# A two-expert layer run as two passes of 256-row tiles, with the sum made on the way instead of at the end

## What was changed

Rows are kept apart by choice. There are two buffers of routed rows: the first pass's rows carry the residual `x2`, their gate, their slot in the second pass and the normalised row; the second pass's rows carry the normalised row, gate and output row. The tile loop now runs 2 x 72 tiles of 256 rows: the first pass adds `x2` to its gated result and scatters it to `joined`, in the order of the second pass; the second pass loads its part of `joined`, adds its own gated result and scatters to the output. The gated add is one VectorE instruction per 128 rows and replaces ScalarE's scaling; VectorE's small copies of gates and destinations become one minimum. The planes, the stores of `x2` and the final accumulating DMAs go. `x` is held in a ring of 4 groups, the raw expert weights have space of their own and are loaded at the third group of the first half; their transposes stay where they were. The hidden chunk is 128 wide, three times, padded, where it was 114. Eight tile buffers and four lanes of scatters stand where two of each stood. The diff, cut to its core:

```diff
+TOPK = 2
+TW = 256
+GT = TW // P
 TU = 8
+TL = 8
+SL = 4
 EC = 3
-ROW = P + 2
+HC = P
+X2, G1, D1, XN, G2, D2 = 0, P, P + 1, P + 2, 2 * P + 2, 2 * P + 3
+ROW = 2 * P + 4
+ROW1, ROW2 = G2, ROW - XN
+FAR = 1 << 23
+LANES = 4
...
-    TOPK = 2
-    NT = N * TOPK // W + NE
     REGION = N + W
-    XROWS = NE * REGION + NE * W
-    assert out.shape[0] == N + W
-
-    assert REGION % P == 0 and (NE - 1) * (REGION // P) + NB < 2048
+    XROWS = (NE + 1) * REGION
+    NT = N // TW + NE
...
-    routed = nc.dram_tensor("routed", [XROWS, ROW], F32).ap()
-    planes = nc.dram_tensor("planes", [TOPK * N + W, P], F32).ap()
+    routed = [nc.dram_tensor("routed_first", [XROWS, ROW1], F32).ap(), nc.dram_tensor("routed_second", [XROWS, ROW2], F32).ap()]
+    joined = nc.dram_tensor("joined", [XROWS + SL * P, P], F32).ap()
...
-        xres = sb("xres", [P, NB, P])
+        xring = sb("xring", [P, LANES, GB, P])
+        raw = sb("raw", [P, 2 * NE * EC * P + NE * EC * HC])
...
+        def scattered_by(st, off, b):
+
+
+            k = st.par * GT + off * GT + b
+            return out_scattered[k % SL], (st.i * (TU * GT // SL) + k // SL + 1) * 16
...
+            def fill(k, row):
+
+                for to in ([routed[0]], [routed[1], joined])[k]:
+                    width = to.shape[1]
+                    sp.dma_start(to[bass.ds(row, TW), :].rearrange("(r p) c -> p r c", p=P),
+                                 filler[:, 0:width].unsqueeze(1).to_broadcast([P, GT, width])).then_inc(fill_landed[k], 16)
...
+                    for k in range(TOPK):
+                        fill(k, 0)
 
                     sp.wait_ge(expert_zero, 3)
...
-                if st.has(-2):
-
-                    g2 = st.g(-2)
-                    after(sp, x2_ready, g2 + 1)
-                    sp.dma_start(out_v[:, bass.ds(g2 * GB, GB), :], xres[:, bass.ds(g2 * GB, GB), :]).then_inc(x2_stored, 16)
 
             gnn_loop(sp, body)
 
 
 
             sp.wait_ge(fill_row_ready, 1)
-            for e in range(NE):
-                row = sp.value_load(fill_row[0:1, e:e + 1], min_val=0, max_val=NE * REGION - W)
-                sp.dma_start(routed[bass.ds(row, W), :].rearrange("(p r) c -> p r c", p=P), filler[:, :, :]).then_inc(fill_landed, 16)
+            for k in range(TOPK):
+                for e in range(NE):
+                    fill(k, sp.value_load(fill_row[0:1, k, e:e + 1], min_val=0, max_val=XROWS - TW))
             sp.wait_ge(routed_landed, 1)
-            sp.wait_ge(fill_landed, 2 * NE * 16)
+            for k in range(TOPK):
+                sp.wait_ge(fill_landed[k], (NE + 1) * (k + 1) * 16)
             sp.wait_ge(table_ready, 1)
 
-            def load_tile(st):
-                p = st.side(0)
-                after(sp, tileT_ps, st.g(-2) + 1)
-                after(sp, meta_taken, st.g(-2) + 1)
-                row = sp.value_load(tile_row[0:1, bass.ds(st.g(0), 1)], min_val=0, max_val=XROWS - W)
-                sp.dma_start(tile[p], routed[bass.ds(row, W), :].rearrange("(p r) c -> p r c", p=P)).then_inc(tile_landed[p], 16)
-
-            for t in range(2):
-                load_tile(Step(0, t, True, NT))
-            with sp.Fori(1, NT // 2) as i:
-                load_tile(Step(i, 0, False, NT))
-                load_tile(Step(i, 1, False, NT))
+            rows_of = tile_row.rearrange("p k t -> p (k t)")
+
+            def first_row(st, off):
+                return sp.value_load(rows_of[0:1, bass.ds(st.g(off), 1)], min_val=0, max_val=XROWS - TW)
+
+            def tile_body(st):
+                if st.has(0):
+                    l, k = st.lane(0, TL), int(st.second(0))
+                    after_apart(sp, yo_ready, st.g(-TL) + 1)
+                    row = first_row(st, 0)
+                    to, width = (X2, XN)[k], (ROW1, ROW2)[k]
+                    sp.dma_start(tile[l][:, :, to:to + width], routed[k][bass.ds(row, TW), :].rearrange("(r p) c -> p r c", p=P)).then_inc(tile_landed[l], 16)
+                if st.has(-2) and st.second(-2):
+                    if st.bounded and st.g(-2) == NT:
+                        for lane in range(SL):
+                            sp.wait_ge(out_scattered[lane], NT * GT // SL * 16)
+                    l = st.lane(-2, TL)
+                    row = first_row(st, -2)
+                    sp.dma_start(tile[l][:, :, X2:X2 + P], joined[bass.ds(row, TW), :].rearrange("(r p) c -> p r c", p=P)).then_inc(add_landed[l], 16)
+
+            tile_loop(sp, tile_body, 0)
...
                 def scatter(which):
 
                     if st.has(-2):
-                        p = st.side(-2)
+                        p = st.lane(-2, LANES)
                         after_apart(pool, slots_ready, g(-2) + 1)
-                        for c, b in which:
-                            pool.indirect_dma_start(routed, bass.IndirectOffsetOnAxis(ap=slot[p][:, c, b:b + 1], axis=0),
-                                                    rows[p][c][:, b, :], None).then_inc(scattered[p], 16)
+                        for b in which:
+                            for k, (at, width) in enumerate(((X2, ROW1), (XN, ROW2))):
+                                pool.indirect_dma_start(routed[k], bass.IndirectOffsetOnAxis(ap=slot[p][:, b, k:k + 1], axis=0),
+                                                        rows[p][:, b, at:at + width], None).then_inc(scattered[p], 16)
...
-            def scatter_out(st):
-                if st.has(-1):
-                    p = st.side(-1)
-                    if st.has(-2):
-
-                        if st.bounded:
-                            more = GB * 16
-                        else:
-                            more = pool.value_load(tile_apart[0:1, bass.ds(st.g(-1), 1)], min_val=0, max_val=GB * 16)
-                        after(pool, out_scattered[st.side(-2)], st.half(-2) * GB * 16 + more)
-                    after_apart(pool, yo_ready, st.g(-1) + 1)
-                    for b in range(GB):
-                        pool.indirect_dma_start(planes, bass.IndirectOffsetOnAxis(ap=dest[p][:, b:b + 1], axis=0),
-                                                yo[p][:, b, :], None).then_inc(out_scattered[p], 16)
-
-            pool.wait_ge(apart_ready, 1)
-            pool.wait_ge(x2_stored, (NG + 1) * 16)
-            tile_loop(pool, scatter_out)
-            for p in range(2):
-                pool.wait_ge(out_scattered[p], NT // 2 * GB * 16)
-            for c in range(TOPK):
-                for t in range(N // W):
-                    flat = [a[r0:r0 + W, :].rearrange("(q r) c -> q (r c)", q=P) for a, r0 in ((out, t * W), (planes, c * N + t * W))]
-                    pool.dma_start(flat[0], flat[1], accum_op=ALU.add, max_dma_last_dim=2048).then_inc(plane_added[c], 16)
-                pool.wait_ge(plane_added[c], N // W * 16)
+            def tile_body(st):
+                if st.has(-2):
+                    p = st.side(-2)
+                    after_apart(pool, yo_ready, st.g(-2) + 1)
+                    to = out if st.second(-2) else joined
+                    for b in range(GT):
+                        if st.has(-2 - SL // GT):
+                            after_apart(pool, *scattered_by(st, -2 - SL // GT, b))
+                        lane, _ = scattered_by(st, -2, b)
+                        pool.indirect_dma_start(to, bass.IndirectOffsetOnAxis(ap=dest[p][:, b:b + 1], axis=0),
+                                                yo[p][:, b, :], None).then_inc(lane, 16)
...
             def silu(st, c):
                 after(act, h13_ps, st.g() * EC + c + 1)
-                act.activation(act1[c][0:HC, :], bank[2 * c][0:HC, :], ACT.Silu, scale=1.0 / WS).then_inc(act1_ready, 1)
+                act.activation(act1[c], bank[2 * c][:, 0:TW], ACT.Silu, scale=1.0 / WS).then_inc(act1_ready, 1)
 
             def hidden_high(st, off, c):
                 after(act, hid_ready, st.g(off) * EC + c + 1)
                 after(act, y_ps, st.g(off - 2) + 1)
-                act.activation(hidh[st.side(off)][c][0:HC, :], hid[c][0:HC, :], ACT.Copy).then_inc(hidh_ready, 1)
+                act.activation(hidh[st.side(off)][c], hid[c], ACT.Copy).then_inc(hidh_ready, 1)
 
             def tile_body(st):
                 if st.has(-1):
@@ -719,24 +777,15 @@
                 if st.has(0):
                     silu(st, 0)
                 if st.has(1):
-                    p = st.side(1)
+                    s = st.side(1)
                     after(act, tileT_ps, st.g(1) + 1)
                     after(act, h13_ps, (st.g(-1) + 1) * EC)
-                    act.activation(tTh[p], bank[6][:, :], ACT.Copy).then_inc(tTh_ready, 1)
+                    act.activation(tTh[s], bank[6][:, 0:TW], ACT.Copy).then_inc(tTh_ready, 1)
                 if st.has(0):
                     hidden_high(st, 0, 0)
                     silu(st, 1)
                     hidden_high(st, 0, 1)
                     silu(st, 2)
-                if st.has(-1):
-
-                    p = st.side(-1)
```

(145 more changed lines are left out.)

284 lines of the change are left out of this document (154 added, 130 removed).

## The computation

```python
# second half; flat is the layer norm of x after the first half
probs = softmax(flat @ router_w.T)                       # 16384 x 8
topk_probs, topk_idx = top_k(probs, 2)
topk_probs = topk_probs / (sum(topk_probs) + 1e-9)
# for each of a row's two experts e:
#   y_e = w2[e] @ (silu(w1[e] @ row) * (w3[e] @ row))    # 128 -> 341 -> 128
x = x + sum over the two experts of gate_e * y_e
```

## Baseline

| | |
|---|---|
| median of 3 runs | 1411.86 us |
| profiled execution | 1411.19 us, span 1409.4 us |
| TensorE busy | 1186.8 us (84%) |
| VectorE busy | 978.3 us (69%) |
| ScalarE busy | 771.1 us (55%) |
| GpSimd busy | 786.3 us (56%) |
| first half, 70 to 835 us | TensorE busy 676.75, VectorE 605.79 |
| tiles, 930 to 1290 us | TensorE busy 358.38, VectorE 263.83, ScalarE 273.11, clock 1.00 |
| last 120 us, 1290 to 1410 us | TensorE busy 11.95, DMA share 0.81, 149 GB/s |

### Its profile

One profiled execution on the slowest core, in us unless ns is written; L12 is line 12 of the kernel. 1 busy time (PEld: TensorE's weight loads), 2 busy tenths in 40 slices (PEclk: granted clock), 3 DMA queues, 4 the chain that ended last, 5 costly groups with the idle time before them and its releaser, 6 DMA issues.

```text
span 1409.4 us, 32792 instructions
## 1 busy us (share of the span) xinstructions
PE 1186.8 (84%) x10208; PEld 889.7 (63%) x10209; DVE 978.3 (69%) x3185; ACT 771.1 (55%) x1497; POOL 786.3 (56%) x782
## 2 busy tenths in 40 slices
PE   3999998999989989899998169999999999999000
PEld 2767776776767767677775147777777777777000
DVE  4588887878878878788877267777777777776000
ACT  4555554545555545455553037777777777776000
POOL 4146554646555555565565124666666666666843
PEclk8999999999999999999999569999999999999555
DMA  3032121212121212121212232232222223232799
GB/s 105 17 129 64 52 72 42 71 42 67 46 63 51 71 42 71 42 71 44 63 45 75 88 109 74 81 87 88 77 84 82 86 78 88 77 83 62 135 183 173
DMA packets 98418, 108.56 MB, mean 77 GB/s; under 512 B 12855, under 2 KB 70050, under 8 KB 98210
## 3 DMA queue, kind: packets, MB, share of 16 engines
q0 software_dynamic: 26624, 52.73, 14.4%
q1 hardware_dynamic: 71714, 54.91, 13.8%
HBM read 58.76 MB, written 65.60 MB: 88 GB/s over the span
## 4 chain that ended last, share of the span: by engine, by line
PE 44%; POOL 21%; issue 15%; DMA 6%; DVE 5%; SPq 3%; ACT 2%; POOLq 0%; ACTq 0%; DVEq 0%
POOL routed L535 10%; PE bank L1302 6%; PE bank L1303 6%; PE bank L1304 6%; PE bank L1092 4%; PE bank L1094 3%; PE bank L1093 3%; POOL out_dram L600 3%; PE bank L1334 3%; PE bank L1335 3%; PE bank L1336 3%; SPq L439 3%; POOL arena L554 2%; DMA xres<-in_L_ffn_w_dram 2%; PE bank L1321 2%
## 5 line engine op out<-in xcount | busy, mean ns | idle before, releaser
L589 POOL DMA_INDIRECT planes<-arena x288 | 301.7, 1048 | 183.6 <-issue 66.0
L535 POOL DMA_INDIRECT routed<-arena x256 | 269.7, 1054 | 101.3 <-issue 67.0
L1039 DVE TENSOR_TENSOR arena<-arena 114x512 f16<-114x512 f32 x216 | 148.9, 689 | 110.1 <-ACT arena L714 110.1
L714 ACT ACTIVATE arena<-arena 114x512 f16<-114x512 f32 x216 | 137.8, 638 | 99.2 <-DVE arena L1033 99.2
L1092 PE MATMUL bank<-w1l,gwh 128*128 128x244 f16 (+5 forms) x672 | 161.5, 253 | 0.0
L1093 PE MATMUL bank<-w3l,gwh 128*128 128x244 f16 (+5 forms) x672 | 161.3, 253 | 0.0
L1094 PE MATMUL bank<-w1l,gwl 128*128 128x244 f16 (+5 forms) x672 | 161.3, 253 | 0.0
L1092 PE MATMUL bank<-arena,gwh 128*128 128x512 f16 x320 | 122.0, 381 | 42.9 <-DVE arena L943 24.1
L1033 DVE SCALAR_TENSOR_TENSOR arena<-bank,arena 114x512 f32<-114x512 f32 x216 | 147.8, 684 | 11.3 <-ACT arena L709 7.1
L1334 PE MATMUL bank<-w2h,arena 114*128 x864 | 150.2, 220 | 2.1 <-ACT arena L738 2.1
L1336 PE MATMUL bank<-w2h,arena 114*128 x864 | 150.0, 220 | 0.0
(11 more groups left out here) (236 smaller groups left out, 3327.2 us busy)
## 6 DMA issues: line engine op xcount, KB each, us to landing
arena<-routed SPq DMA_DIRECT2D x72, 260.0 KB
out_dram<-planes POOLq DMA_DIRECT2D x64, 256.0 KB, 16.3
xres<-in_x_dram SPq DMA_DIRECT2D x32, 256.0 KB, 3.6
arena<-in_adj_dram SPq DMA_DIRECT2D x32, 256.0 KB, 2.9
out_dram<-xres SPq DMA_DIRECT2D x32, 256.0 KB, 3.1
planes<-arena POOLq DMA_INDIRECT x288
routed<-filler SPq DMA_DIRECT2D x16, 260.0 KB, 3.9
routed<-arena POOLq DMA_INDIRECT x256
```

The costliest lines, as they stand in the source:

```text
L535: pool.indirect_dma_start(routed, bass.IndirectOffsetOnAxis(ap=slot[p][:, c, b:b + 1], axis=0), rows[p][c][:, b, :], None).then_inc(scatte ...
L589: pool.indirect_dma_start(planes, bass.IndirectOffsetOnAxis(ap=dest[p][:, b:b + 1], axis=0), yo[p][:, b, :], None).then_inc(out_scattered[ ...
L714: act.activation(hidh[st.side(off)][c][0:HC, :], hid[c][0:HC, :], ACT.Copy).then_inc(hidh_ready, 1)
L1039: dve.tensor_tensor(hidl[p][c][0:HC, :], hid[c][0:HC, :], hidh[p][c][0:HC, :], ALU.subtract).then_inc(hidl_ready, 1)
```

## A guess before measuring

The prediction took the tile loop to become bound by VectorE and ScalarE. Its terms summed as 1412 - 94 - 29 - 5 + 10 + 193 = 1487 us, taken as 1480, with a range of 1400 to 1530.

## Measured

New time over old: 1.0212, so slower.

The changed kernel takes 1441.31 us (median of 4 runs, 1437.17 to 1446.18) where the kernel before takes 1412.2; the ratio is 1.0212, with a 95% interval from 1.0176 to 1.0249. It is slower, as was forecast, but by 29 us where 68 were forecast.

What follows compares the result with a forecast made beforehand.

Steps and rivals of the forecast that it cites:

- The loop turns from TensorE-bound to bound by VectorE and ScalarE: Tile loop: 256 rows take 4.5 us following VectorE and ScalarE in program order, where TensorE needs 3.2.
- Its size: Tile loop: 144 tiles at 4.5 us take 650 us, 193 more than the 457 of 72 tiles at 6.35.
- the ends of the trips: Tile loop: an addition, given no size, to two exposed trips through ScalarE at 0.5 us each per 256-row tile.
- Dropped copies: First half: copies no longer made on VectorE may give 5 us.
- The seam: Between first half and tile loop: the chain's 29.11 us wait for expert weights goes; fillers and pass turn cost about 10.
- The tail: End of the kernel: the planes' adding, from 1315.80 us to the span's end at 1409.4, goes, some 94 us.
- The strongest way to the other side: Tile loop: VectorE and ScalarE overlap better, 3.6 us a tile, about 1355 us; chance of faster by over 0.5%: 0.13.
- The range, 1400 to 1530 us: Whole kernel: the range around the predicted 1480 us, said to cover 4.2 to 4.85 us a tile.

Runs made afterwards that it cites:

- run 80: Not a run's label: "run" is a verb, two passes of 512 rows run 80 tiles; the changed kernel with only tile size put back took 1406.97 us.

## Looking back

### Why the prediction was right in direction and wrong in size

**The main cause.** The kernel got slower because the change makes the tile loop 160.7 us longer, 638.7 us instead of 478.0, and gives back only 127.8 us in the other stages. The direction was forecast rightly, by the right mechanism. The size was not: 68 us were forecast and 29 measured, since the loop's growth was put too high and what the first half gives back too low. The loop was bound by TensorE at 6.35 us per 512 rows. It is now bound by VectorE and ScalarE handing each tile to and fro: product on one, high half on the other, low half on the first again, 4.31 us per 256 rows. Three things show that. The chain that ended last left TensorE for those two engines, but for one place in eight tiles. With the tile put back to 512 rows alone, 512 rows took 7.08 us instead of 8.62. And with the same instructions, only with the gated adds moved into VectorE's wait for ScalarE, 256 rows took 3.77 us in a steady tile and the kernel 1373.7 us instead of 1441.3, faster than the kernel before.

**How the 160.7 us divide.** Per 512 rows, in the steady tile of four kernels:

| | scaled on ScalarE | gated add on VectorE |
|---|---|---|
| tiles of 512 | 6.35 (before) | 7.08 |
| two tiles of 256 | 7.52 (leaves out the additions) | 8.62 (the change) |

From 6.35 to 7.08 is the price of all but the tile's size, 0.73 us; the four gated adds, which TensorE's 6.35 us had not contained, take 1.04 us of that tile's chain. (The chunk's padding from 114 to 128 shows in neither engine: the low half takes 689 ns before and 693 padded, the high half 638 and 630.) From 7.08 to 8.62 is the price of halving, 1.54 us. Over 72 x 512 rows that is 53 and 111 us, 164 in all; the loop's start, turn and end are 3 us shorter than before. The division depends on the order: by the lower left corner halving costs 1.17 us and the gated add, by then at 256 rows, 1.10. That corner holds a pause of TensorE for the next expert's number; with the number loaded at the head of the tile it is 7.46. Why halving costs: VectorE's float instruction with two tensor inputs took 689 ns at 512 columns and 425 at 256, so a line through both leaves an estimated 161 ns that do not shrink; ScalarE's took 638 and 416. Seven such VectorE instructions and two uncovered trips through ScalarE come twice as often for the same rows. The Trainium skill says the same in "VectorE: DVE Perf Modes", section on the TRN2 errata: a single large tile pays the fixed part once, "many small tiles pay it per-tile", and its formula for a float32 tensor_tensor add, (N+151)/0.96, gives an estimate of 424 ns for 256 columns. The trace agrees, at 425 ns for the low half, a subtraction. Its advice to tile at 512 or more is borne out at 8.62 against 7.08 us.

**But 512 rows in two passes is no free lunch.** Each pass must have enough tiles for any split over eight experts, 32 + 8 of 512 rows or 64 + 8 of 256. So two passes of 512 run 80 tiles where one pass ran 72, and 80 x 7.08 = 566 us against 457. With the tile size alone put back the kernel took 1406.97 us, only 0.35% below the kernel before: what the tail gives back is by then spent on the longer loop (109 us: eight extra tiles and 0.73 us more for each 512 rows).

**Point by point.**

- *The loop turns from TensorE-bound to bound by VectorE and ScalarE.* Right, and it is the whole reason for a slower kernel.
- *Its size: from 457 to 650 us, 193 more.* This is the term that was mis-sized; it measured 160.7 us. The tile was put at 4.5 us and took 4.31, which is 621 and not 650 us for 144. The forecast named seven VectorE instructions at 0.35 us, two trips through ScalarE at 0.5 and 0.7 for the destination and the adds: 4.15 us, and the 0.35 left over, for the ends of the trips, had no row behind it. Measured, the seven took 2.61 us where 2.45 were put, the waits for ScalarE 1.11 (two of 0.48 and one of 0.15) where 1.0, and the destination and adds 0.59 where 0.7. That is 0.16 us beyond the named terms and not 0.35: the ends were the part that was too large. Besides, the loop of before was counted as 72 bare periods, 457 us, while from its first transpose to its last scatter it takes 478.0; after the change start, turn and end add 18 us to the 621. Leaving the ends out of both loops cancels all but 3 us; the 29 us of the period are the error. The tiles at the turns of the loop, 4.4 us and more, are in the 18 us.
- *Dropped copies give 5 us in the first half.* Mis-sized too: 23.4 us. TensorE waited 23.0 us, between 100 and 740 us, for one low half on VectorE, right behind a copy of 128x512, 0.42 us, and two additions on four columns, 1.0 us together (13.0 us over 13 groups). After the change the copy and one addition are gone, the other is on integers at 194 ns, and that wait is gone from the list. With a copy and two such additions put back alone the wait was 31.4 us and the kernel 30.7 us slower. The 23.4 us are of one execution each; five kernels that share the changed first half reached its border at 739.0 to 744.9 us, the changed one last, so they are rather the least. VectorE was busy 79% of that stage and looked like the lesser engine; the place of the work in its order, ahead of something that TensorE needs, decided.
- *The seam: 29 us of waiting for the weights go, fillers and the turn cost 10.* This stretch, from the end of the first half to the first tile, got 16.4 us shorter. The wait for the weights is gone; the writing of the filler rows starts at 765.9 us and its last block lands at 792.5, 27 us, where it took 13.4 us before (819.0 to 832.5), 13 more. The turn between the passes, in the loop, costs little: around it the gated adds start 7.51, 4.91 and 5.37 us apart instead of 4.31, 4.9 us in all. Wait, fillers and turn together were forecast at 19 us saved.
- *The tail: 94 us go.* The stretch behind the last scatter fell by 88.0, from 95.4 us to 7.4.
- *The strongest way to the other side: the tile takes 3.6 us and the time is about 1355 us.* It did not happen by itself, but it was a matter of order, not of the work: with the adds in the wait a steady tile takes 3.77 us and the kernel 1373.7.
- *The range, 1400 to 1530 us, was said to cover 4.2 to 4.85 us a tile.* By the forecast's own sum these give 1442 and 1535 us; 1400 us would be 3.9 us a tile. With the measured 4.31 us the sum gives 1458 us. The kernel took 1441.31, chiefly because the first half gave back 18 us more than forecast: the time lies in the range, but two errors of the sum pull the same way.

The forecast sum was +75 us and the profiled difference is +32.9. Of the 42 us between, 32 are the loop, 18 the first half, and 9 go the other way at seam and tail together.

**What stays open.** Why an addition on four float columns takes 543 to 718 ns at that place, while one on integers at the same place takes 194, was not tried. Whether TensorE's pause for the next expert's number costs anything in the changed kernel was not tried by itself either, nor why the two tiles behind a turn of the loop stay long once the adds are moved. How much of the 23.4 us in the first half belongs to anything other than those three instructions (the dropped stores of x2, the ring in place of the whole of x) was not separated; the kernel with such instructions put back loses more than the change had gained.

### What to carry to other kernels

Before halving a tile, follow one tile through the engines that hand it to and fro, not only the busiest engine: the fixed part of each instruction and of each wait for the other engine does not shrink with it, and an engine that is 73% busy can be one step from the bound. When an engine waits for another inside its own order, put work there that does not depend on the answer; here that alone was worth 68 us. Small instructions in front of a result that the bounding engine needs can make it wait, even when their own engine is idle a fifth of the time.

### What the runs showed of the hardware that was not expected

- A VectorE addition of a constant on 128x4 floats with a stride, right behind a 128x512 copy, took 543 ns in the kernel before and 718 ns in the run with the copies put back; on 128x4 integers, in the same place without the copy, 194 ns.
- Loading the next expert's number on TensorE between the products with w2 and the last chunk left TensorE standing for 0.39 us in most tiles of the kernel that scales on ScalarE. There the path along TensorE was as long as VectorE's and ScalarE's, and moving the load to the head of the tile saved 13 us (1386.4 to 1373.3), though the steady tile only fell from 3.75 to 3.73 us.
- A turn of the loop, once in eight tiles, makes the tile there 4.4 to 4.7 us long instead of 4.31 in the changed kernel; with the adds moved into the wait it makes two tiles long, about 4.5 and 4.2 us instead of 3.75.
